# A fused attention, recurrence, LSTM and experts kernel: the recurrence's low part on VectorE, its input products one slot earlier, and another deal of the expert products

**Trace summary.** One profiled execution on the slowest core, in us unless ns is written; L12 is line 12 of the kernel. 1 busy time (PEld: TensorE's weight loads), 2 busy tenths in 40 slices (PEclk: granted clock), 3 DMA queues, 4 the chain that ended last, 5 costly groups with the idle time before them and its releaser, 6 DMA issues.

```text
span 555.5 us, 16534 instructions
## 1 busy us (share of the span) xinstructions
PE 439.2 (79%) x5723; PEld 381.5 (69%) x5723; DVE 311.4 (56%) x1733; ACT 225.2 (41%) x1319; POOL 187.8 (34%) x499
## 2 busy tenths in 40 slices
PE   5738689859995999599959996899689955995392
PEld 5437378658884888488848884888578954894282
DVE  2876136466646664666466656665574444444427
ACT  1302214322753275326532653265426432642242
POOL 0606664416351634263416351625162111100000
PEclk9857555555896589657975896579755565556557
DMA  7710000000000000000000000000000000000001
GB/s 228 217 32 0 2 2 2 1 4 2 1 4 1 2 4 3 2 2 0 0 0 0 0 0 0 0 3 2 1 3 2 1 2 2 2 2 2 0 1 38
DMA packets 8136, 7.90 MB, mean 14 GB/s; under 512 B 1831, under 2 KB 6572, under 8 KB 8076
## 3 DMA queue, kind: packets, MB, share of 16 engines
q1 hardware_dynamic: 8076, 7.13, 4.3%
HBM read 6.61 MB, written 0.52 MB: 13 GB/s over the span
## 4 chain that ended last, share of the span: by engine, by line
PE 51%; DVE 23%; ACT 11%; issue 8%; POOL 6%; DMA 1%; POOLq 0%; SPq 0%; DVEq 0%; ACTq 0%
PE gates_bank L575 9%; PE gates_bank L579 5%; DVE cell L1088 5%; PE h_bank L606 5%; DVE cell_prod L1085 4%; ACT cell_bank L773 4%; ACT cell L760 4%; DVE h_hi L1092 4%; PE q_bank L620 3%; PE k_bank L543 3%; PE k_bank L481 3%; PE y_bank L606 3%; PE y_bank L620 3%; PE k_bank L503 3%; PE gates_bank L559 2%
## 5 line engine op out<-in xcount | busy, mean ns | idle before, releaser
L575 PE MATMUL gates_bank<-h_hi,wl_parts 128*128 128x4 f16 x2040 | 94.2, 168 | 67.9 <-DVE h_hi L1092 65.3
L575 PEld LDWEIGHTS gates_bank<-h_hi,wl_parts 128*128 128x128 f16 x2040 | 82.0, 105 | 95.1 <-DVE h_hi L1092 92.4
L853 POOL TENSOR_TENSOR r_lo<-r_full,r_hi 128x4 f16<-128x4 f32 x256 | 51.9, 203 | 238.7 <-ACT r_full L749 235.9
L1085 DVE SCALAR_TENSOR_TENSOR cell_prod<-cell 128x8 f32<-128x8 f32 x256 | 44.1, 172 | 107.1 <-ACT cell L760 102.0
L760 ACT ACTIVATE cell<-gates_bank 128x16 f32<-128x16 f32 x256 | 47.3, 185 | 137.5 <-PE gates_bank L579 130.4
L773 ACT ACTIVATE cell_bank<-cell 128x4 f32<-128x4 f32 x256 | 45.4, 177 | 82.2 <-DVE cell L1088 82.1
L1092 DVE SCALAR_TENSOR_TENSOR h_hi<-cell,cell_bank 128x4 f16<-128x4 f32 x256 | 40.4, 158 | 64.4 <-ACT cell_bank L773 64.4
L804 POOL TENSOR_TENSOR prod<-q_s,kd_s 128x384 f32<-128x384 f32 x64 | 64.2, 1006 | 26.6 <-ACT q_s L701 14.1
L579 PE MATMUL gates_bank<-h_lo,wl_parts 128*128 128x4 f16 x1020 | 65.6, 169 | 0.0
L748 ACT ACTIVATE r_hi<-rec_bank 128x4 f16<-128x4 f32 x256 | 44.6, 174 | 26.1 <-PE rec_bank L594 23.2
L1088 DVE SCALAR_TENSOR_TENSOR cell<-cell_prod 128x4 f32<-128x4 f32 x256 | 47.5, 186 | 8.7
(11 more groups left out here) (199 smaller groups left out, 877.1 us busy)
## 6 DMA issues: line engine op xcount, KB each, us to landing
fw_s<-in_fw SPq DMA_DIRECT2D x10, 256.0 KB
x_in<-in_xT SPq DMA_DIRECT2D x1, 512.0 KB, 3.6
wk_s<-in_wk SPq DMA_DIRECT2D x1, 512.0 KB, 4.4
wv_s<-in_wv SPq DMA_DIRECT2D x1, 512.0 KB, 5.9
wq_s<-in_wq SPq DMA_DIRECT2D x1, 512.0 KB, 5.9
wo_s<-in_wo SPq DMA_DIRECT2D x1, 512.0 KB, 6.2
out_y<-acc SPq DMA_DIRECT2D x1, 448.0 KB, 3.3
spread_f<-in_spread SPq DMA_DIRECT2D x6, 64.0 KB, 3.9
```

The lines of the kernel that those rows point to most:

```text
L575: pe.matmul(gates_ps[half][:, gate, col, :], wl_parts[:, part, gate * P:(gate + 1) * P], h_hi[:], start=False, stop=False, skip_group_chec ...
L853: pool.tensor_tensor(r_lo[:], r_full[:, ring, :], r_hi[:], ALU.subtract).then_inc(r_lo_ready, 1)
L1085: dve.scalar_tensor_tensor(cell_prod[:], cell[:, 0:2, :], 1.0, cell[:, 3:5, :], ALU.add, ALU.mult).then_inc(cell_prod_ready, 1)
```

**Old kernel.**

- median of 3 runs: 557.81 us (556.88 to 557.85)
- profiled execution, its own time: 557.26 us
- its span in the trace: 555.5 us
- busy: PE, PE weight load: 439.2 us (79%), 381.5 us (69%)
- busy: DVE, ACT, POOL: 311.4 us (56%), 225.2 us (41%), 187.8 us (34%)
- chain that ended last: PE 51%, DVE 23%, ACT 11%, issue 8%, POOL 6%
- LSTM steps, first to last start of their gate tanh: 83.4 to 526.6 us

**Computes.**

```python
x = x + L0(x)   # 16 heads of 64; each token attends to a condition key and its neighbours t-1, t, t+1
x = x + L1(x)   # h = tanh(x_t @ Wx + b + h @ Wh), 256 steps in sequence
x = x + L2(x)   # LSTM, 128 wide, 256 steps in sequence
x = x + L3(x)   # 4 gated experts and a shared one: gelu(x @ w1 + b1) @ w2 + b2, 128 -> 512 -> 128
                # the gate weights need the mean of x over all 256 tokens
```

**Change tried.** The low part of the recurrence, `r_lo = r_full - r_hi`, is formed on VectorE right behind the LSTM's `h_lo` in iterations 0 to 7; in iteration -1 it stays on GpSimd. `rec_input` goes from behind `lstm` in slot s to the end of slot s - 1. In slot 0 of iterations with experts, the two hidden-layer products stand ahead of the attention's work, on TensorE and on ScalarE. Iterations 6 and 7 deal their 40 expert products as 2 in each of slots 0 to 9 and 1 in each of slots 10 to 29; they had 2 in slots 0 to 11, 3 in slots 12 to 16 and 1 in slot 17.

```diff
+BESIDE_LAST = Experts([(layer, n) for layer in (W1, W2) for n in range(NET)], [2] * 10 + [1] * 20 + [0] * 2)
...
 def experts_of(i):
-    return ALONE if isinstance(i, int) and i == NCHUNK else BESIDE_LSTM
+    if isinstance(i, int) and i >= NCHUNK - 2:
+        return ALONE if i == NCHUNK else BESIDE_LAST
+    return BESIDE_LSTM
...
# TensorE, slot s
                     r = rec_step(i, s) if do_rec else None
-                    k = block_of(i, XWR_SLOTS, s) if do_rec else None
-                    if k is not None:
-                        if isinstance(k, int) and k == 0:
-                            pe.wait_ge(rec_weights, 1)
-                        rec_input(k, k_half(k, XWR_SLOTS, s))
                     if r is not None:
                         recurrence(r, s)
+                    if do_experts and s == 0:
+                        for layer, n, hb in experts.units(s):
+                            hidden(i - 1, n, hb)
...
                     if do_experts:
-                        for layer, n, hb in experts.units(s):
+                        for layer, n, hb in experts.units(s) if s else []:
                             (hidden if layer is W1 else expert_out)(i - 1, n, hb)
...
                     if do_rec:
+                        k = block_of(i, XWR_SLOTS, s + 1)
+                        if k is not None:
+                            if isinstance(k, int) and k == 0:
+                                pe.wait_ge(rec_weights, 1)
+                            rec_input(k, k_half(k, XWR_SLOTS, s + 1))
...
# ScalarE, slot s
                     if do_attn:
+                        if do_experts and s == 0:
+                            for layer, n, hb in experts.units(s):
+                                hidden(i - 1, n, hb)
...
                         for layer, n, hb in experts.units(s):
-                            if layer is W1:
+                            if layer is W1 and do_attn and s == 0:
+                                pass
+                            elif layer is W1:
                                 hidden(i - 1, n, hb)
...
# GpSimd, slot s
-                    if r is not None:
+                    if r is not None and not do_lstm:
                         pool.wait_ge(r_full_ready, r + 1)
                         ring = ring_of(r, s)
                         pool.tensor_tensor(r_lo[:], r_full[:, ring, :], r_hi[:], ALU.subtract).then_inc(r_lo_ready, 1)
...
# VectorE, slot s
                     if do_lstm:
                         lstm(i, s)
+                        r = rec_step(i, s)
+                        if r is not None:
+                            dve.wait_ge(r_full_ready, r + 1)
+                            ring = ring_of(r, s)
+                            dve.tensor_tensor(r_lo[:], r_full[:, ring, :], r_hi[:], ALU.subtract).then_inc(r_lo_ready, 1)
```

More of the change, by code:

```diff
@@ L867, in iteration @@
                     if do_experts:
-                        if s == BASE_SLOT and experts is BESIDE_LSTM:
+                        if s == BASE_SLOT and experts is not ALONE:
                             add_base(i - 1)
```

**Forecast.** In iterations 6 and 7 a latency chain through VectorE, ScalarE and TensorE bounds each slot, except where TensorE is late with its products. 3.9 + 1.4 - 0.8 - 1.2 = 3.3 us off 557.8 gives 554.5 us, range 550.5 to 558.3.

**After the run.** The kernel now needs 2.0% more time.

The kernel after takes 569.03 us (565.94 to 570.55, 4 runs) against 557.43 us; the ratio is 1.0202, with a 95% interval of 1.0156 to 1.0247. It is 11.6 us slower. The profiled execution took 569.61 us.

The account below looks back on a forecast made before the run.

Parts of the forecast that it names:

- The failed step: VectorE behind h_lo: the low part delays the 0.56 us weighting products by about 0.08 us; 1.2 us charged.
- The strongest rival: VectorE: 68 steps each pay a whole 0.16 us operation, 10.9 us against 4.5 gained, 564.2 us; slower given 0.14.
- The flat deal: Iterations 6 and 7, TensorE: fewer expert products in slots 10 to 16; about 1.9 and 2.0 us, 3.9 us off.
- Experts first in slot 0: Iterations 1 to 5, slot 0: experts hide TensorE's 0.27 us wait for the residual before its first key product; 1.4 us off.
- The input products one slot earlier: Slots 26 to 25: saves some 0.17 us, makes TensorE late by 0.3; 0.13 lost in each of six iterations, 0.8 us.

**Why the prediction was wrong.**

The forecast was 554.5 us (550.5 to 558.3), faster; the kernel took 569.03 us, slower by 11.6.

**Main cause: r_lo collides with GpSimd.** The failed step was that the low part, put on VectorE behind h_lo, would do no more than delay the next operation by 0.08 us, 1.2 us in all. That takes it for an undisturbed operation of 0.16 us, as h_lo is, whose shape it has. But h_lo reads one operand from PSUM and r_lo reads both from SBUF, and one of GpSimd's 1.0 us products (in slot 26 of some iterations a pair sum) was often already running, which reads SBUF too. In 48 of 234 steps r_lo took 0.23 to 0.78 us in place of 0.16, ending 0.02 us after GpSimd's operation; the excess sums to 19.9 us. Where r_lo started first, in 43 other steps with such an overlap, it took at most 0.165 us. Moved behind the cell, where it ends before GpSimd's product starts, it took at most 0.165 us everywhere and the kernel 554.92 us, 14.1 less. With r_lo back on GpSimd and in its place on VectorE a spare operation that has one operand in PSUM, that operation took at most 0.153 us, and the kernel 553.61; with the colliding r_lo and a loop body of the same length it took 560.68, 7.1 us more (some 10 by the ratios to the kernel before). So neither one more VectorE operation nor its place alone costs the time, but two SBUF operands behind a GpSimd operation that is already reading. The granted clock is no rival: it was 0.651 to 0.666 in the kernel after and 0.649 to 0.665 with r_lo behind the cell. The Trainium skill, "SBUF — State Buffer", section "SBUF: two separate sides", says that of a VectorE instruction with two SBUF inputs and a GpSimd instruction that reads SBUF the one that starts first has the shared ports for its whole length and the other blocks. The trace agrees: in slot 6 of iteration 4 r_lo started 0.37 us behind GpSimd's product, took 0.65 us and ended at 335.14 us, the product at 335.12.

**Second cause: a stall at the loop's return**, which the forecast did not have at all. r_lo and the register instructions for its wait lengthened VectorE's loop body from 246 to 300 instructions, and VectorE then stood 2.7 us at each of the two returns, a net 2 us each over slots 0 and 1. Without that one wait per step the body has 278 instructions, the stalls are gone, and the queue of instruction loads moves 25 packets in place of 35. The kernel takes 560.68 us, 8.4 less, or 6.0 less by the ratio; only 4.0 us of it stand in the slots of the stall, and where the rest comes from was not isolated. The Trainium skill, "Runtime: NRT & Kernel Launch", section "Instruction fetch mechanics", says that a branch to a target outside the two blocks at hand forces a load before execution goes on. That the stall and the packets come and go together agrees; whether the length or the position of the body decides was not separated.

**The strongest rival** in the forecast had the right direction and the wrong mechanism: 68 steps that each pay the whole 0.16 us of a VectorE operation, 564.2 us. The spare operation paid just that and cost 1 to 2 us. The loss sat in fewer steps, at 0.41 us of excess each.

**The flat deal** was forecast at 3.9 us off, by fewer expert products in slots 10 to 16 of iterations 6 and 7. That was right: alone it brought 3.4 us by the times (553.93 against 557.37) and 4.4 us by the steps of the two iterations (109.2 to 104.8). Slots 10 to 13 of iteration 6 fell to 1.61 us each, and slot 9 gave back 0.37 of the 0.45 expected.

**Experts first in slot 0** did what was said and more there: slots 0 and 1 became 2.3 us shorter in sum with the low part on GpSimd, where 1.4 was forecast. But slots 2 to 9 became 4.6 us longer in that run, of which 0.7 show with the flat deal alone too. Why was not isolated. By the times this and the moved input products together gain 1.4 us (552.55 against 553.93), by the steps 0.3, and neither is clear of the spread.

**The input products one slot earlier** were forecast to lose 0.8 us, as 0.3 in slot 25 against 0.17 in slot 26. In iteration 4 slot 25 grew by 0.13 (1.68 to 1.81) and slot 26 shrank by 0.22 (1.84 to 1.62); with the low part on GpSimd slot 25 stayed at 1.68 and slot 26 took 1.75. Over iterations 0 to 5 the two slots became 0.3 us shorter in both kernels: a small gain, the sign missed.

Sum over the profiled steps: moving r_lo back takes 15.6 us off the kernel after (455.0 to 439.3), of which 12.9 also go when it only stops colliding.

**What to carry to other kernels.**

Before an operation is moved from GpSimd to VectorE, look at where its operands lie and at what GpSimd does at that moment: with two SBUF operands, behind the start of a GpSimd operation that reads SBUF, it waits for that operation's end. So put it where it starts or ends before GpSimd's operation (here behind the cell, 14 us better with the same instructions), or keep one operand in PSUM. Price it by a row with the same kinds of operands, not only the same shape. And count an engine's instructions in a loop body: if the body grows, look for "issue" idle time at the loop's line and for more packets in the queue of instruction loads.

**What the runs showed of the hardware that was not expected.**

- The collision works the other way too. In the kernel before, GpSimd's r_lo was already running when the cell operation, which reads two SBUF operands, started in 210 of 256 steps, by 0.03 us or less in most; there the cell operation had a median of 189 ns and ended 0.01 us behind r_lo. In the 39 steps without overlap it took at most 164 ns. With r_lo on VectorE its median was 161 ns, and steps that wait for nothing outside the LSTM's own chain fell from 1.64 to 1.62 us.
- In a loop body of 32 steps, 22 register instructions, for a wait that another wait covered, decided between a stall of 2.7 us at each loop return and none (300 against 278 instructions).
- TensorE's granted clock did not rise with more even work: from 430 to 530 us it was 0.53 before and 0.50, the lower level, in the kernel after and with the low part back on GpSimd, though TensorE was busy 88.6 and 83.9 us in place of 70.5. The two stretches do not hold quite the same work; iterations 6 and 7 were shorter all the same.
